# Attention stage written out half by half, with part of the softmax sums added by accumulating DMAs and P V gathered in two blocks

## What was changed

The loop over groups of four halves is replaced by 64 halves written out, with the order of the maximum tiles kept in one list (`fills`). P V is gathered in two blocks of four chunks instead of four blocks of two. GpSimd adds chunks 0 to 4 instead of 0 to 5; chunks 5 and 6 are added to `acc` by two accumulating DMAs that GpSimd issues, one after the other (`join`), and TensorE's sums take `acc` and one chunk instead of `acc` and two. The sums of a half come later in the half after it, at unit 28 instead of 21. The loads of the queries are split by half instead of by head, those of the keys stay by head. The high part of the maxima is copied by VectorE instead of ScalarE, and the two maxima of a column are combined by a reduction.

```diff
         TILES = COLS * NB
         RING = 3
         MRING = 4
-        AHEAD = 20
-        TURN = TILES - AHEAD + 5
-        ENTRIES = TILES + 1
-        PER = U // 4
-        GATHER_AT = 5
-        SUM_STEP = 2
-        BEFORE_SUMS = SUM_STEP * PER + GATHER_AT
-        PLACES = U + 1
-        ADDED = 6
+        LAG = 5
+        AHEAD = 14
+        BLOCKS = 2
+        PER = U // BLOCKS
+        CHUNKS = KC // BLOCKS
+        GATHER_AT = 4
+        BEFORE_SUMS = U - 8 + GATHER_AT
+        ADDED = 5
+        JOINED = 2
         A = HG * (ADDED - 1)
...
+        joined = [sem(f"joined{s}") for s in range(JOINED)]
...
-        def halves(eng, half):
-            for r in range(4):
-                half(0, r)
-            with eng.Fori(1, NH // 4 - 1) as i:
-                for r in range(4):
-                    half(i, r)
-            for r in range(4):
-                half(NH // 4 - 1, r)
...
+            return place(n + 1, BEFORE_SUMS) - 1 if n + 1 < NH else place(n, U - 1) + 1
+
+
+        fills = []
+        for t in range(NH):
+            fills += [("tile", t, k) for k in range(LAG)] + ([("turn", t - 1, 0)] if t else [])
+            fills += [("tile", t, k) for k in range(LAG, TILES)]
+        fills.append(("turn", NH - 1, 0))
+        last_tile = [fills.index(("tile", t, TILES - 1)) for t in range(NH)]
+        turned = [fills.index(("turn", t, 0)) for t in range(NH)]
+
+        begin = [turned[0] + 1]
+        begin += [min(turned[n] + 1 + AHEAD - LAG, len(fills)) for n in range(1, NH)] + [len(fills)]
+
+        def fills_at(n, u):
+            span = begin[n + 1] - begin[n]
+            return range(begin[n] + u * span // U, begin[n] + (u + 1) * span // U)
...
+            def load_q(g, j):
+                p = g % 2
                 for row, s in enumerate((0, 0, 1)):
-                    sp.dma_start(q_stack[p][row * DH:(row + 1) * DH, :, h, :].bitcast(F32),
-                                 q_half[s][g, h * DH:(h + 1) * DH, :].rearrange("d (j t) -> d j t", j=NB)
-                                 ).then_inc(done, 16)
+                    sp.dma_start(q_stack[p][row * DH:(row + 1) * DH, j, :, :].bitcast(F32),
+                                 q_half[s][g, :, j * BLK:(j + 1) * BLK].rearrange("(h d) t -> d h t", h=HG)
+                                 ).then_inc(q_loaded[p][j], 16)
...
+            def half(n):
+                g = n // 2
+                if n > 0:
+                    sp.wait_ge(scored, place(n - 1, U - 1) + 1)
+                    if n % 2 == 1 and g + 2 < NG:
+                        load_q(g + 2, 0)
+                    if n % 2 == 0 and g + 1 < NG:
+                        for h in range(HG):
+                            load_k(g + 1, h)
+                        load_q(g + 1, 1)
+                        sp.wait_ge(gathered, n * BLOCKS)
+                        load_v(g + 1)
+                    store_raw(n - 1)
+                if n > 1:
                     store_inverse(n - 2)
-                if ("turn", 1, 0) in entries(n):
-                    set_maxima(r + 1, used(n, entries(n).index(("turn", 1, 0))) + 1)
-                if not early(n, 1):
+                if n + 1 < NH:
+                    set_maxima(n + 1)
...
+            def gather(n, step):
+                p = n // 2 % 2
                 if step == 0:
-                    pe.wait_ge(v_loaded[p], i * 16 + 16)
-                    if not early(n, 1):
+                    pe.wait_ge(v_loaded[p], n // 4 * 16 + 16)
+                    if n > 0:
                         pe.wait_ge(raw_made, n)
                 pe.wait_ge(read_out, place(n, (step + 1) * PER - 1) + 1)
-                for kc in range(2 * step, 2 * step + 2):
+                for kc in range(CHUNKS * step, CHUNKS * (step + 1)):
                     for h in range(HG):
                         last = nc.tensor.matmul(out_bank[h * DH:(h + 1) * DH, :], v_in[p][:, kc, h * DH:(h + 1) * DH],
                                                 prob[kc][:, h, :], tile_position=(0, h * DH),
                                                 start=kc == 0, stop=kc == KC - 1)
                 last.then_inc(gathered, 1)
...
-            def make_sums(n, odd):
-                pe.wait_ge(pool_added, (n + 1) * A)
+            def make_sums(n):
+                bank = score[sums_place(n) % RING]
+                pe.wait_ge(joined[JOINED - 1], (n + 1) * 16)
                 pe.wait_ge(read_out, sums_place(n) - (RING - 1))
-                parts = [acc[odd]] + prob[ADDED:]
+                parts = [acc[n % 2]] + prob[ADDED + JOINED:]
                 for k, part in enumerate(parts):
                     for h in range(HG):
-                        last = nc.tensor.matmul(sums_bank(n)[h * DH:(h + 1) * DH, :], ones_block[:], part[:, h, :],
+                        last = nc.tensor.matmul(bank[h * DH:(h + 1) * DH, :], ones_block[:], part[:, h, :],
                                                 start=k == 0, stop=k == len(parts) - 1, tile_position=(0, h * DH))
                 last.then_inc(scored, 1)
...
+            for e in range(begin[0]):
+                fill(e)
+            for n in range(NH):
+                for u in range(U):
+                    unit(n, u)
+                    for e in fills_at(n, u):
+                        fill(e)
+                    if u % PER == GATHER_AT - 1:
+                        if u >= PER:
+                            gather(n, u // PER - 1)
+                        elif n > 0:
+                            gather(n - 1, BLOCKS - 1)
+                    if u == BEFORE_SUMS - 1 and n > 0:
+                        make_sums(n - 1)
+            gather(NH - 1, BLOCKS - 1)
+            make_sums(NH - 1)
...
-            def half(i, r):
-                n = i * 4 + r
-                if not early(n, 2):
+            def join(n, s):
+
+                if s == 0:
+                    pool.wait_ge(pool_added, n * A + A)
+                else:
+                    pool.wait_ge(joined[s - 1], n * 16 + 16)
+                pool.wait_ge(read_out, place(n, (ADDED + s + 1) * HG - 1) + 1)
+                nc.gpsimd.dma_start(acc[n % 2][:], prob[ADDED + s][:], accum_op=ALU.add).then_inc(joined[s], 16)
+
+            for n in range(NH):
+                if n > 1:
                     pool.wait_ge(scored, sums_place(n - 2) + 1)
-                total = acc[r % 2]
+                total = acc[n % 2]
                 for kc in range(1, ADDED):
+                    if kc == 2 and n > 0:
+                        join(n - 1, 1)
                     for h in range(HG):
                         pool.wait_ge(read_out, place(n, kc * HG + h) + 1)
                         if kc > 1:
                             pool.wait_ge(pool_added, n * A + (HG * (kc - 2) + h + 1))
                         nc.gpsimd.tensor_tensor(total[:, h, :], prob[0][:, h, :] if kc == 1 else total[:, h, :],
                                                 prob[kc][:, h, :], ALU.add).then_inc(pool_added, 1)
-
-            halves(pool, half)
+                join(n, 0)
+            join(NH - 1, 1)
...
-                    if h == 0 and not early(n, 1):
-                        act.wait_ge(gathered, n * 4 + (kc // 2 - 3))
+                    if h == 0 and n > 0:
+                        act.wait_ge(gathered, (n - 1) * BLOCKS + kc // CHUNKS + 1)
                         if kc < ADDED:
-                            act.wait_ge(pool_added, n * A + (HG * max(kc, 1) - A))
+                            act.wait_ge(pool_added, (n - 1) * A + HG * max(kc, 1))
+                        elif kc < ADDED + JOINED:
+                            act.wait_ge(joined[kc - ADDED], n * 16)
                     act.wait_ge(scored, place(n, u) + 1)
-                    nc.scalar.activation(prob[kc][:, h, :], place_bank(n, u)[:], ACT.Exp).then_inc(read_out, 1)
-                    if u == RAW_AT and not early(n, 1):
-                        take_raw(n - 1, r + 3, i * 2 + (r - 1) // 2)
-                    if u == turn:
-                        maxima_high(m_of(r, turn), n + 1, used(n, turn) + 1)
-
-            maxima_high(m_bank[TILES % MRING], 0, TILES + 1)
-            halves(act, half)
-            take_raw(NH - 1, 1, NH // 2 - 1)
+                    nc.scalar.activation(prob[kc][:, h, :], score[place(n, u) % RING][:], ACT.Exp).then_inc(read_out, 1)
...
-                    dve.wait_ge(max_high, n + (ahead + 1))
+                    if t > 0:
+                        dve.wait_ge(max_set, t * 32)
+                    nc.vector.tensor_copy(max_half[0][:], bank[0:COLS, 0:P]).then_inc(max_high, 1)
+                    dve.wait_ge(max_high, t + 1)
...
-            def combine(odd, count):
-                dve.wait_ge(m_free, count)
-                nc.vector.tensor_tensor(neg_max[:], neg_part[odd][:, 0, :], neg_part[odd][:, 1, :], ALU.min
+            def combine(t):
+                dve.wait_ge(m_free, last_tile[t] + 1)
```

(216 more changed lines are left out.)

6 lines of the change are left out of this document (removed).

## What the kernel has to compute

```python
q = _split_heads(q_in @ Wq.T)
k = _split_heads(mem @ Wk.T)
v = _split_heads(mem @ Wv.T)
scores = jnp.einsum('bhqd,bhkd->bhqk', q, k) / jnp.sqrt(jnp.float32(D_HEAD))
scores = jnp.where(mem_mask, scores, -jnp.inf)
attn = jax.nn.softmax(scores, axis=-1)
out = jnp.einsum('bhqk,bhkd->bhqd', attn, v)
...
x = x + _L0_xattn_ref(_layernorm(x, axis=-1), ctx_1024, ...)
x = x + _L0_ffn_ref(_layernorm(x, axis=-1), ...)
```

## Where the time went without the edit

| | |
|---|---|
| median of 3 runs | 3282.38 us (3272.19 to 3283.9) |
| profiled execution, its own time | 3270.64 us |
| its span | 3268.6 us |
| TensorE busy (matmuls) | 3106.9 us, 95% |
| VectorE busy | 2185.5 us, 67% |
| ScalarE busy | 1555.7 us, 48% |
| GpSimd busy | 1782.6 us, 55% |
| granted TensorE clock, mean | 0.966 |
| attention stage, by the first and last copy of its P V (`b_raw`) | 717.4 to 2441.0 us |

### Profiler output for the unedited kernel

One profiled execution on the slowest core, in us unless ns is written; L12 is line 12 of the kernel. 1 busy time (PEld: TensorE's weight loads), 2 busy tenths in 40 slices (PEclk: granted clock), 3 DMA queues, 4 the chain that ended last, 5 costly groups with the idle time before them and its releaser, 6 DMA issues. The chain is left out here.

```text
span 3268.6 us, 57485 instructions
## 1 busy us (share of the span) xinstructions
PE 3106.9 (95%) x16048; PEld 2007.7 (61%) x16048; DVE 2185.5 (67%) x3728; ACT 1555.7 (48%) x2955; POOL 1782.6 (55%) x1355
## 2 busy tenths in 40 slices
PE   6999999789999999999999999999984999999998
PEld 5888888545554555445455554454533888888887
DVE  4544454387777777777777777777724677777775
ACT  2222222146666666666566666666652334433442
POOL 0000000059988898889888988898972122222220
PEclk8999999879999999999999999999996999999999
DMA  5555555423231313131313132323203232233221
GB/s 182 206 205 205 193 205 179 155 70 102 67 92 58 100 56 101 56 102 56 101 56 102 56 93 65 96 62 88 70 12 102 77 103 83 71 103 103 78 76 52
DMA packets 212988, 330.23 MB, mean 101 GB/s; under 512 B 43137, under 2 KB 78025, under 8 KB 212873
## 3 DMA queue, kind: packets, MB, share of 16 engines
q1 hardware_dynamic: 212872, 329.07, 32.2%
HBM read 209.20 MB, written 118.10 MB: 100 GB/s over the span
## 5 line engine op out<-in xcount | busy, mean ns | idle before, releaser
L717 DVE TENSOR_REDUCE b_neg_part<-b_m 128x1 f32<-128x512 f32 x2048 | 1256.2, 679 | 455.3 <-PE b_m L608 455.1
L657 POOL TENSOR_TENSOR b_acc<-b_acc,b_prob 128x512 f32<-128x512 f32 x1024 | 1274.3, 1280 | 4.8 <-ACT b_prob L698 4.8
L698 ACT ACTIVATE b_prob<-b_score 128x512 f32<-128x512 f32 x2048 | 1049.0, 623 | 401.4 <-PE b_score L572 367.8
L572 PE MATMUL b_score<-b_q_stack,b_k_stack 99*128 99x512 f32 x2048 | 859.4, 421 | 37.1 <-ACT b_prob L698 30.6
L608 PE MATMUL b_m<-b_k_stack,b_q_stack 97*128 97x512 f32 x2048 | 839.0, 414 | 21.5 <-DMA b_k_stack<-mask_rows 21.3
L572 PEld LDWEIGHTS b_score<-b_q_stack,b_k_stack 99*128 99x128 f32 x2048 | 389.3, 190 | 422.7 <-issue 221.6
L584 PE MATMUL b_out<-b_prob,b_v_in 128*32 128x512 f32 x4096 | 514.6, 622 | 1.2 <-ACT b_prob L698 1.2
L608 PEld LDWEIGHTS b_m<-b_k_stack,b_q_stack 97*128 97x128 f32 x2048 | 397.5, 194 | 121.0 <-DVE b_neg_part L717 44.4
L657 POOL TENSOR_TENSOR b_acc<-b_prob 128x512 f32<-128x512 f32 x256 | 322.6, 1280 | 213.2 <-ACT b_prob L698 213.2
L271 POOL TENSOR_TENSOR a_rstd<-a_variance,a_power 128x4 f32<-128x4 f32 x16 | 16.2, 1011 | 520.4 <-DVE a_variance L321 520.4
L584 PEld LDWEIGHTS b_out<-b_prob,b_v_in 128*32 128x32 f32 x4096 | 109.5, 112 | 253.3 <-issue 183.3
(11 more groups left out here) (85 smaller groups left out, 2838.8 us busy)
## 6 DMA issues: line engine op xcount, KB each, us to landing
b_q_stack<-q_half SPq DMA_DIRECT2D x384, 128.0 KB
b_k_stack<-k_half SPq DMA_DIRECT2D x384, 128.0 KB
q_half<-a_q_out SPq DMA_DIRECT2D x32, 1024.0 KB, 6.1
k_half<-a_k_out SPq DMA_DIRECT2D x32, 1024.0 KB, 5.4
a_x_in<-in_x_dram SPq DMA_DIRECT2D x16, 1024.0 KB, 7.9
a_c_in<-in_ctx_dram SPq DMA_DIRECT2D x16, 1024.0 KB, 5.7
v_rows<-a_v_out SPq DMA_DIRECT2D x64, 256.0 KB, 2.9
b_v_in<-v_rows SPq DMA_DIRECT2D x32, 512.0 KB, 4.3
```

Source lines behind the costliest of these rows:

```text
L572: nc.tensor.matmul(place_bank(n, u)[:], k_stack[p][:, h, kc * P:(kc + 1) * P], q_stack[p][:, r % 2, h, :], start=True, stop=True).then_inc ...
L657: nc.gpsimd.tensor_tensor(total[:, h, :], prob[0][:, h, :] if kc == 1 else total[:, h, :], prob[kc][:, h, :], ALU.add).then_inc(pool_added, 1)
L698: nc.scalar.activation(prob[kc][:, h, :], place_bank(n, u)[:], ACT.Exp).then_inc(read_out, 1)
L717: nc.vector.tensor_reduce(neg_part[odd][:, j, col:col + 1], bank[:], mybir.AxisListType.X, ALU.max, negate=True).then_inc(m_free, 1)
```

## Forecast, written ahead of the run

The prediction took TensorE to set the pace in the attention stage. From 3282 us it subtracted 61 us for loop ends and 55 us for smaller sums, giving 3166 us; it forecast 3165 us, range 3115 to 3320.

## Timing with the edit

The edit cost 1.4% of the run time.

The changed kernel took 3321.63 us (median of 4 runs, 3313.86 to 3330.0) against 3277.28 us of the kernel before beside it: ratio 1.0137, 95% interval 1.0109 to 1.0165. It is 1.4% slower, where 3165 us had been forecast.

The account below looks back on a forecast made before the run.

Parts of the forecast that it names:

- The loop ends: Attention stage, ends of the loop bodies: writing the halves out removes 0.95 us a half, 64 x 0.95 = 61 us.
- The smaller sums on TensorE: One of three partial sums leaves TensorE: eight matmuls, 0.86 us a half, 55 us in all.
- The two blocks of P V: Two blocks instead of four save a few tenths of a microsecond a half, left out; ScalarE may starve but has idle time.
- The accumulation: Two accumulating DMA issues on GpSimd replace four of its twenty additions; by busy time GpSimd stays below TensorE.
- the chain on GpSimd: Additions, accumulation and issues within a half: 29.4 us if landing takes 12 us, kernel near 3410 us; chance of slower 0.22.
- The landing time: 1 MB accumulating DMA: near 8 us thought likelier and fitting, 12 us too slow; a plain transfer took 6.1 us.

## Review

### Why the prediction was wrong

The change made the kernel 1.4% slower, 3321.6 against 3277.3 us, because of the accumulating DMAs. Without them, and with TensorE's work left as the change made it (the sums then lack two chunks), the kernel took 3167.8 us. With them, ScalarE has to wait in about every second half until the second accumulation of the half before has landed, because it is to overwrite the chunk that this accumulation reads. Those waits come to 93.0 us in 38 places by the trace. The last sums wait another 11.2 us at the end of the stage. The remaining 50 us are about what the lowered clock costs: behind a wait in which TensorE was busy 0.85 of 5 us, the next 4 us ran at a granted clock of 0.57, and its mean from 900 to 2250 us was 0.97 where it was 1.00 without the accumulations. By an estimate, 3% of TensorE's 1274 busy us in these 1350 us is 38 us, or some 50 us over the 1778 us of the stage. How they really divide was not measured.

The prediction's sum came out where nothing waits for the accumulations: it gave 3166 us, and without them 3167.8 us were measured.

Point by point:

- **The loop ends: right.** The prediction gave 61 us for writing the halves out. With that done, four blocks of P V kept and the accumulating DMAs undone, the kernel took 3211.9 us against 3270.7 us before, 59 us faster. The split loads and VectorE's copy are in that run as well, but a steady half was no shorter with them, 26.54 us against 26.41. In the trace before the change the copies of P V show it directly: 13 of their distances, one at each turn of the loop, are 30.4 to 32.1 us instead of 26.4, together 58 us more. The Trainium skill, "TensorE: Matmul & The Clock Gate", Part 1, says that the clock has two states, 1.2 and 2.4 GHz, set by how busy the engine has been. The rows agree: before the change a score matmul took 0.77 us right behind a loop end with 2.31 us of idle time, at a granted clock of 0.51 from 1450.87 to 1452.80 us, and 0.40 us in a steady half, at 1.00 from 1500 to 1520 us.
- **The smaller sums on TensorE: right in size.** The prediction said that one partial sum less saves TensorE 0.86 us a half. With four blocks of P V and the accumulating DMAs, the halves that don't wait for a DMA are 25.73 us long, where they are 26.54 us with four blocks and GpSimd adding all six chunks: 0.81 us.
- **The two blocks of P V: the wrong sign.** The prediction left them out as a saving of a few tenths of a microsecond a half, and let ScalarE starve because it had idle time enough. In the change as made the two blocks cost 15 us against four (3321.6 against 3306.5 us). Without accumulating DMAs and with the sums moved right behind a block, they cost 53 us (3265.1 against 3211.9 us). There TensorE works 3.6 us on one block and then 2.7 us on the sums, and VectorE and ScalarE run dry: VectorE's waits for TensorE were 7.4 us a half, against 6.3 with four blocks. Behind the block TensorE can't make it up, because it has to wait for VectorE to free the four banks of maximum tiles: these waits of its weight loads were 122.6 us from 900 to 2250 us, against 26.2 with four blocks. Pairs of a score tile and a maximum tile then followed at 0.60 us, and at 0.47 where nothing held them.
- **The accumulation: the step that failed.** The prediction's way to a slower kernel was the chain on GpSimd: with a landing of 12 us its additions and issues would need 29.4 us a half, with the likelier 8 us they would fit. GpSimd's chain didn't set the pace: GpSimd waited 440.0 us for exponentials, and only 12.0 us in 7 places for the first accumulation before issuing the second. What the prediction put at nothing is the wait of ScalarE: an accumulating DMA keeps its source occupied until it has landed, and ScalarE's next write of chunk 6 is the deadline. In a long half ScalarE went on 13 us after the second accumulation was issued and had waited 4.42 us, so the deadline was about 8.5 us after the issue. A landing of 6.9 us meets it and one of 12.9 us does not.
- **The landing time: 8 us was too low for the halves that count.** The landing was 6.9 us in a half with 0.02 MB of other hardware-queue traffic and 12.9 us in one with 2.06 MB, above all the loads for the next group; the median was 9.1 us. With the loads of queries and keys cut to a row each, the accumulations landed in 8.0 us in the median and at most 9.8, and the kernel took 3197.2 us. So 124 of the 154 us that the accumulations cost appear only together with the loads. The loads alone cost nothing that shows: without accumulations, halves with loads and halves without were both 25.8 us long. The Trainium skill, "DMA: Bandwidth & Descriptors", section "Anatomy of one DMA — SWDGE (gpsimd) path", gives 2.0 us plus the bytes over 436 GB/s for a DMA issued by GpSimd; by that, an estimate for 1 MB is 4.4 us. The undisturbed accumulation took 6.9 us here, and the measured number decides.

In sum, with the halves written out 59 us were won. Exchanging a sixth GpSimd chunk and a TensorE sum for two accumulations then lost 95 us (3306.5 against 3211.9 us, four blocks in both), and going to two blocks another 15 us. Taken in the other order the two blocks lose 53 us and the accumulations 57 us, but the kernel between them has its sums right behind a block, which the change avoids.

### What to carry to other kernels

A DMA that replaces an engine's arithmetic holds its source buffer until it lands; price it by the time from its issue to the next write of that source, with the landing time of the stretch in which the other loads run, not a median. Merging blocks on the busiest engine saves its entries, but compare the block's length, with whatever stands right behind it, with what the consumers have queued: 3.6 us of P V and 2.7 us of sums against three score banks and four maximum banks were too long here. A loop end in a kernel paced by TensorE is worth looking for in the trace: its gap and the slow clock behind it made most of 59 us here.

### What had not been expected of the hardware

One 1 MB accumulating transfer inside the on-chip memory landed in 6.9 us alone and in 12.9 us beside 2.06 MB of other traffic, above all loads; the DMA share was 1.03 in 7 of those us, so the engines were full. By an estimate from the shares in the 14 us from 1533 to 1547, the accumulation took 36.3% or 5.1 us of all 16 engines and the other traffic 54.0% or 7.6 us, together 12.7 us, about the landing that was measured.
